# Stage joints of a four-stage layer: barriers made of semaphores alone, GpSimd not drained at them

## The edit

The barriers at the four joints become semaphore-only. `no_gpsimd_drain=True` ends a block with a plain drain of the other engines and a barrier of semaphores, without the drain of GpSimd's DMA queue; `sem_only=True` does the same for the second barrier. Nothing else is changed: no load, buffer, wait or instruction of a stage.

```diff
     def end(self):
         self.nc.clear_and_free_semaphores(self.sems)
-        self.nc.all_engine_barrier()
+        self.nc.all_engine_barrier(sem_only=True)
...
         side_product_done = s.sem("side_product_done")
-        block = ctx.enter_context(nc.Block())
+        block = ctx.enter_context(nc.Block(no_gpsimd_drain=True))
...
         unit_low = s.sem("unit_low")
-        block = ctx.enter_context(nc.Block())
+        block = ctx.enter_context(nc.Block(no_gpsimd_drain=True))
...
         row_stats_done = s.sem("row_stats_done")
-        block = ctx.enter_context(nc.Block())
+        block = ctx.enter_context(nc.Block(no_gpsimd_drain=True))
...
         out_added = s.sem("out_added")
-        block = ctx.enter_context(nc.Block())
+        block = ctx.enter_context(nc.Block(no_gpsimd_drain=True))
```

## The program it belongs to

```python
x = x + xattn(layernorm(x))   # read -> attention of 16 heads -> write; then read -> gated MLP -> write
x = x + gqa(layernorm(x))     # q, k, v and o: w = (codes - 8) * scales, codes are int32 holding 0..15
x = x + ffn(layernorm(x))     # dense 2048x2048, plus a routed low-rank part of 16 experts
```

## Where the time went without the edit

| | |
|---|---|
| time, median of 3 runs | 582.41 us (582.21 to 583.93) |
| the profiled execution's own time | 581.74 us |
| its span on the slowest core, core 0 | 579.9 us (the cores: 572.2 to 579.9) |
| busy share of that span | PE 69%, VectorE 60%, ScalarE 47%, GpSimd 19% |
| stage `m`, last VectorE work | ends at about 172.5 us |
| stage `g`, first work of any engine | 265.8 us |
| stage `g`, last work | about 522.5 us |
| code loads | 40 of 512 KB landed each, issued from 111.7 to 361.7 us |

### Profiler output for the unedited kernel

One profiled execution on the slowest core, in us unless ns is written; L12 is line 12 of the kernel. 1 busy time (PEld: TensorE's weight loads), 2 busy tenths in 40 slices (PEclk: granted clock), 3 DMA queues, 4 the chain that ended last, 5 costly groups with the idle time before them and its releaser, 6 DMA issues. The chain is left out here.

```text
span 579.9 us, 9876 instructions; the slowest of 8 cores (572.2 to 579.9 us)
## 1 busy us (share of the span) xinstructions
PE 398.5 (69%) x3942; PEld 345.6 (60%) x3942; DVE 345.5 (60%) x520; ACT 271.4 (47%) x818; POOL 110.1 (19%) x129
## 2 busy tenths in 40 slices
PE   3678968767950000005799787988898889975996
PEld 3657858656740000005698687978787887864764
DVE  3787284697580000006968688756576667667696
ACT  0464425656610000001666675387747776745562
POOL 0450016676530000001111211000000000003353
PEclk9958898787985555556889998799989999998999
DMA  7999505199999999992399999940010000499200
GB/s 216 342 320 334 197 1 151 11 80 83 86 84 87 88 86 85 88 90 59 37 77 84 86 86 86 88 48 1 3 35 13 3 1 2 148 310 337 115 1 36
DMA packets 20433, 59.23 MB, mean 102 GB/s; under 512 B 5522, under 2 KB 6034, under 8 KB 20132
## 3 DMA queue, kind: packets, MB, share of 16 engines
q0 software_dynamic: 5760, 20.97, 43.1%
q1 hardware_dynamic: 11394, 36.55, 19.2%
q10 hardware_dynamic: 3234, 1.09, 1.0%
HBM read 120.99 MB, written 0.52 MB: 210 GB/s over the span
## 5 line engine op out<-in xcount | busy, mean ns | idle before, releaser
L1643 PE MATMUL g_bank<-g_low_XH,ring 128*128 128x128 f16 x768 | 97.6, 226 | 20.5 <-DVE g_bank L1425 10.3
L1551 ACT ACTIVATE g_bank<-g_bank,tables_ST 128x128 f32<-128x128 f32 x284 | 78.2, 362 | 50.9 <-PE g_bank L1644 50.3
L1644 PE MATMUL g_bank<-g_low_XL,ring 128*128 128x128 f16 x768 | 97.2, 226 | 0.0
L1425 DVE TENSOR_TENSOR g_bank<-g_bank,tables_ST 128x512 f32<-128x512 f32 x119 | 78.4, 694 | 26.8 <-PE g_bank L1644 25.7
L1643 PEld LDWEIGHTS g_bank<-g_low_XH,ring 128*128 128x128 fp8e4 x768 | 77.0, 101 | 26.6 <-DVE g_bank L1425 13.3
L304 POOL TENSOR_TENSOR WL<-ring,WH 128x512 fp32r<-128x512 f32 x49 | 66.9, 1377 | 65.9 <-ACT WH L295 65.6
L1644 PEld LDWEIGHTS g_bank<-g_low_XL,ring 128*128 128x128 fp8e4 x768 | 78.0, 102 | 1.2 <-issue 1.0
L295 ACT ACTIVATE WH<-ring 128x512 fp32r<-128x512 f32 x105 | 62.5, 629 | 29.4 <-PE f_bank L326 10.8
L380 PE MATMUL g_bank<-identity 128*128 128x128 f32 x24 | 4.8, 386 | 98.9 <-PEq L178 98.9
L1643 PE MATMUL g_bank<-g_CH,ring 128*128 128x128 f16 x512 | 63.1, 221 | 10.4 <-ACT g_bank L1551 9.1
L304 DVE TENSOR_TENSOR WL<-ring,WH 128x512 fp32r<-128x512 f32 x56 | 58.4, 1078 | 19.7 <-ACT WH L295 19.5
(11 more groups left out here) (336 smaller groups left out, 799.7 us busy)
## 6 DMA issues: line engine op xcount, KB each, us to landing
ring<-in_g_stream POOLq DMA_DIRECT2D x40, 512.0 KB, 28.1
ring<-in_m_stream SPq DMA_DIRECT2D x26, 512.0 KB, 19.4
ring<-in_f_stream SPq DMA_DIRECT2D x24, 512.0 KB, 17.1
ring<-in_a_stream SPq DMA_DIRECT2D x8, 512.0 KB, 14.6
residual<-in_x SPq DMA_DIRECT2D x4, 256.0 KB, 6.4
early<-in_a_read SPq DMA_DIRECT2D x1, 1024.0 KB, 11.3
early<-in_m_read SPq DMA_DIRECT2D x1, 1024.0 KB, 5.0
early<-in_g_scale_rows SPq DMA_DIRECT2D x1, 768.0 KB, 5.1
```

The costliest lines, as they stand in the source:

```text
L1425: dve.tensor_tensor(scaled_to(c, k), blocks4(chain_bank(c)[:, :]), ratio(c, k).unsqueeze(2).broadcast_to([P, 4, P]), ALU.mult).then_inc(sc ...
L1551: last = act.activation(dst[:, j, :], src[:, j, :], ACT.Copy, scale=ratio(c, k)[:, j:j + 1])
L1643: pe.matmul(bank[:, cols], codes[:, cols], high[:, k, :], start=k == 0 and j == 0, stop=False, skip_group_check=True)
L1644: mm = pe.matmul(bank[:, cols], codes[:, cols], low_part[:, k, :], start=False, stop=True, skip_group_check=True)
```

## Measured

New time over old: 0.8425, so faster.

The changed kernel takes 491.02 us (median of 4 runs, 489.86 to 491.63) against 582.31 us before: the ratio of the mean times is 0.8425, with a 95% interval of 0.8402 to 0.8449. The medians differ by 91.3 us. In the profiled execution core 0 is again the slowest, with a span of 489.5 us instead of 579.9.

A forecast was written before the change was run, and what follows sets the result against it. The prediction took the joint of m and g to wait for the drain of GpSimd's queue: 582.4 - 91.3 (this joint) - 1.5 (other joints) = 489.6, say 490 us, with 2 us for loads offset by a warmer clock; range 484 to 498.

The forecast's parts named there:

- The term for the joint: Joint of m and g: VectorE's 93.3 us wait for GpSimd's queue goes, less 2 us left, so 91.3 us.
- The 2 us left over: Joint of m and g: cost without loads in flight, from 3.1 us idle between a and m, about 1 TensorE's first work.
- That `g` would not wait for its codes afterwards: Stage g, started 91.3 us earlier: code loads still land before use, the last near 365 us, wanted near 420.
- The loads were said to run beside the first half of `g`: Stage g: code loads now run beside its first half and the scale rows' load, for which 2 us were added.
- The term of 1.5 us for the other joints: The joints other than m and g: perhaps 0.5 us saved at each, 1.5 us in all.
- Two terms of 2 us: Stage g: 2 us added for loads running beside it, about as much given back by a warmer clock at its start.
- Loads beside `g` were to slow it: First half of g: code loads beside it and beside the scale rows' load add 2 us.
- The clock of TensorE was to be warmer without the stall: Start of g: a warmer clock gives back about the 2 us added for the loads.
- The rival: Joint: semaphore clearing or another step still waits for GpSimd's queue, stall stays, about 585 us; chance of slower 0.02.

## Review

### Why the prediction was right

491.0 us were measured where 490 (484 to 498) were forecast.

The main cause of the outcome: GpSimd's drain at the end of `m`'s block waited until every code load in flight had landed, 98.9 us on the slowest core, and all engines stood behind it. It was read before the change from one wait (VectorE idle for 93.3 us behind the barrier), from DMA engines that were busy nearly throughout, and from the slowest load, issued at 161.3 us and landed at 263.9. The runs confirm it from both sides, in a set in which the kernel before took 587.5 us. With the drain at that one joint taken out (and the barrier behind it made semaphore-only), the kernel took 495.65 us and VectorE waited 0.95 us. With every drain left in but 12 of the 24 loads issued later, it took 514.4 us, VectorE waited 18.8 us, and the drain ended 73.3 us earlier than with 24 loads, 6.1 us for each load that was not in flight. Wherever a profile shows this drain with loads in flight, 56 times over all cores of the four kernels that have it, it ends 0.8 to 2.3 us behind the last packet of the code loads.

The term for the joint was 93.3 less 2 left over, 91.3 us. It measured 93.3 less 1.3, 92.0 us. The size was right to 0.7 us. The 2 us left over came from a misreading of the joint between `a` and `m`, where VectorE is idle for 3.13 us and about 1 us of that was taken for TensorE's first work. This is TensorE's line there in the kernel before:

```profile
87.89 3.65 PE L373 MATMUL m_bank<-identity,hidden 128*128 128x128 f32 x16 [6.68 <-PEq L178]
```

VectorE is idle from 86.74 to 89.87 us and TensorE starts at 87.89, so about 2 us are TensorE's first work and 1.15 us the joint, close to the 1.3 us that were left.

That `g` would not wait for its codes afterwards was the step on which the gain hung. The forecast put the landing of the last load at 365 us, by 6.25 us a load counted on from the end of the stall, and its use near 420 us. It landed at 369.0 us. No wait of TensorE in `g` is put down to a load, and the stage takes 257.2 us as before (257.3). The loads were said to run beside the first half of `g`; they ran beside it from 173.9 to 369.0 us, three quarters of the stage, and that cost nothing either.

The term of 1.5 us for the other joints, 0.5 us each, was mis-sized: it is nil. Between `a` and `m` VectorE is idle for 3.13 us before and after, to the last digit. Before the change GpSimd's drain there took 1.36 us, from 80.2 us on, and was over before VectorE had finished its work at 86.7. A drain costs only what it outlasts the last engine by, and there it outlasts none. Between `g` and `f` the wait on core 0 even went from 2.2 to 3.3 us. What held that joint is SyncE, which issues 24 loads of the next stage in a row as its last act: the issues ran for 26.0 us and ended at 524.2 before, and for 27.1 us to 433.2 after, 1.1 and 2.2 us behind the end of VectorE's drain. This is no effect of the change: over the eight cores that wait is 1.0 to 3.6 us before and 1.0 to 3.3 after, and it is 1.0 wherever SyncE is done first.

Two terms of 2 us cancelled in the forecast, and both were nil. That the sum still came within 1.4 us of the 491.0 measured is luck in these small terms: 582.4 less the 92.0 of the joint alone is 490.4. Loads beside `g` were to slow it: they did not. The stage's TensorE time in a stretch of 60 us is 52.62 us with the DMA engines 7% busy and 52.62 us with them 101% busy. The clock of TensorE was to be warmer without the stall: it was not. TensorE's last work in `m` is over at 167.0 us, and even the short joint leaves it idle for 6.5 us. These are stretches of the kernel after from 168.5 to 176 us, then the first of `g` in the kernel before; the granted clock, as a share of 2.4 GHz, stands third from the end of each line:

```profile
168.50:170.00 1.50, 0.00 (x0) 0.00 (x0) 1.47 (x3) 0.00 (x0) 0.00 (x0) 1.00 0.99 85
170.00:172.00 2.00, 0.00 (x0) 0.00 (x0) 2.00 (x3) 0.00 (x0) 0.00 (x0) 0.70 1.00 82
172.00:173.50 1.50, 0.00 (x0) 0.01 (x1) 0.57 (x1) 0.00 (x0) 0.02 (x1) 0.50 1.04 90
173.50:176.00 2.50, 2.48 (x12) 2.50 (x12) 2.12 (x4) 0.00 (x0) 0.58 (x7) 0.50 0.97 84
```

```profile
265.70:268.00 2.30, 2.19 (x10) 2.22 (x11) 2.19 (x4) 0.00 (x0) 0.60 (x7) 0.50 0.53 163
```

So `g` starts at the lower level, 1.2 GHz, after 6.5 us of idling just as after 98.9, and the stretch from 6 to 26 us behind its start runs at a mean of 0.87 in both kernels. The Trainium skill, page "TensorE: Matmul & The Clock Gate", section "Part 1: The HAM clock gate (the "warmup" mystery)", says that an idle TensorE is put to half rate, from the full 2.4 GHz; the trace agrees, with 0.50 at 172 us.

The rival was that another step of the joint would still wait for GpSimd's queue, at about 585 us. It did not come true, and the trace says why. The clearing of the semaphores carries a drain of GpSimd of its own, also after the change, of 83 to 145 ns, and the ordinary barrier has one of 34 to 45 ns; neither waits for loads. What was not foreseen is that of the two lines changed at each joint only the block's counts: the second barrier had no wait for the DMA queue to lose. With the blocks' drains of GpSimd alone taken out the kernel took 498.75 us and the wait at the joint was 1.4 us; with the barriers behind the blocks alone made semaphore-only the kernel took 586.1 us, where the kernel before took 587.5.

What stays open: the 0.5 us by which `f` was longer on core 0 is not explained, and is as small as the spread between runs. Why one drain of GpSimd waits for its loads and the two others do not can't be read from the records, which give all three the same name.

### What to carry to other kernels

Where all engines are idle and the DMA engines are not, look for a drain of the engine that issued the transfers: its record gives its length, and it costs what it outlasts the last engine by. If loads are meant to cross a stage's end and their readers wait for semaphores of their own that nobody clears there, the stage can end without that drain; here making only the barrier behind it semaphore-only gained nothing (586.1 us against 587.5). Before counting the gain, count whether the next stage, started early, will still find its data: here a load takes 6.25 us to arrive and 5.45 us to be used up, and the difference was covered by nine loads that had landed before `g` began.

### What the runs showed of the hardware

GpSimd's drain at a block's end waits until the transfers that it issued have landed (98.9 us with 16 loads of 512 KB outstanding by the packet records, 24.4 us where 12 had been issued in all and some 4 were outstanding, 1.4 us at the end of `a`, before any had been issued). The drains of TensorE, VectorE and ScalarE took 0.7 to 2.6 us. SyncE's took at most 0.14 us and does not wait for SyncE's own loads: in the kernel before it started at 524.2 us, 1.9 us behind the issue of a load that landed at 540.2.

A load that shares the DMA engines with the code loads is slower: the 768 KB of scale rows, issued by SyncE at the start of `g`, landed in 5.1 us behind the stall, when the engines were empty, and in 14.0 us in the kernel after. The Trainium skill, page "DMA: Bandwidth & Descriptors", section "Queues, rings and completion order", says that an engine takes turns between the queues that have work for it, packet by packet; the trace agrees so far as this load landed in 14.0 us although some 90 us of code loads were queued before it. The 640 KB of routing weights, issued by ScalarE late in `g` in packets of mostly 320 bytes, show the same more sharply: they landed in 5.5 us on empty engines and in 31.5 us in the kernel after. While both were under way, from 343 to 363 us, the two queues started nearly the same number of packets in each 4 us (66 to 96 against 86 to 96), though the packets of the code loads are mostly of 4096 bytes. Nothing waits for that load here: it lands at 370.7 us, and `f` starts at 434.4.
